# An eight-layer linear-attention encoder stage: states summed in column groups, attention in two row groups, and three additions on other engines

### What is the reference?

```python
def layer(h, p):
    q = phi((h @ wq + bq).reshape(b, s, H, DH))          # phi(t) = elu(t) + 1
    k = phi((h @ wk + bk).reshape(b, s, H, DH))
    v = (h @ wv + bv).reshape(b, s, H, DH)
    kv = jnp.einsum('bshd,bshm->bhdm', k, v)
    z = 1.0 / (jnp.einsum('bshd,bhd->bsh', q, k.sum(axis=1)) + 1e-06)
    att = jnp.einsum('bshd,bhdm,bsh->bshm', q, kv, z).reshape(b, s, d)
    h = h + att @ wo + bo
    h = _ln(h, g1, be1)
    y = jax.nn.gelu(h @ w1 + c1, approximate=False) @ w2 + c2
    return (_ln(h + y, g2, be2), None)
```

### What does the change do?

The state sum becomes four products per tile, one for each group of 32 features (four heads), each 128 tokens x 32 keys against 33 columns (32 values and a one); their results lie in four column groups of TensorE's array, and so on four groups of 32 partitions. Keys and values are stored in groups of 33 columns for that. Two groups of 32 features share a half, so the masked state has 64 + 8 columns instead of 128 + 16, and the attention product is made as two products with 64 rows of contraction each, into banks 5 and 6, which the feed-forward also uses. VectorE now makes the queries plus one, ahead of the key and value bias; the exponential of the queries waits for that bias addition. The two additions of bias columns (bo and c2) move from VectorE to GpSimd. The name by_four is a view of 32-column groups.

```diff
--- before.py
+++ after.py
@@ -515,7 +515,7 @@
 for _name, _width in LAYER.items():
     LAYER_AT[_name] = (sum(LAYER[n] for n in LAYER_AT), _width)
 LAYER_WIDTH = sum(LAYER.values())
-ST = P + H
+ST = P // 2 + H // 2
 
 
 def encoder_layouts(f, rows):
@@ -535,6 +535,8 @@
         "dram_layers": np.ascontiguousarray(np.stack(layers), dtype=np.float32),
         "own_head": np.ascontiguousarray(feature[:, None] // HD == feature[None, :] // HD, dtype=np.float32),
         "own_head16": np.ascontiguousarray(feature[:, None] // HD == np.arange(H)[None, :], dtype=np.float32),
+        "own_half": np.ascontiguousarray(feature[:, None] // HD % (H // 2) == np.concatenate(
+            [np.arange(P // 2) // HD, np.arange(H // 2)])[None, :], dtype=np.float32),
         "L2_final": np.concatenate([rows(f["L2_attn_gf"]), rows(f["L2_attn_bef"])], 1),
     }
 
@@ -3133,8 +3135,18 @@
 
 
 U2 = L2 * B
-KV = 2 * P + 1
+GROUP = 32 + 1
+KV = 8 * GROUP
 LOW, HIGH = slice(0, S), slice(S, 2 * S)
+
+
+def keys(kv):
+
+    return kv[:, 0:QT * 4 * GROUP].rearrange("p (g n) -> p g n", n=GROUP)[:, :, 0:32]
+
+
+def by_four(ap):
+    return ap[:, :].rearrange("p (g n) -> p g n", n=32)
 
 
 def layer_weights(k, u):
@@ -3175,17 +3187,26 @@
         kk, kv = k.sb(f"e2_k{u % 2}", [P, S]), k.sb(f"e2_kv{u % 2}", [P, QT * KV])
         T.wait_ge(k.sem("e2_qk"), u + 1)
         if u:
-            T.wait_ge(k.sem("e2_att"), u)
+            T.wait_ge(k.sem("e2_state"), u)
         for t in range(QT):
-            m = T.matmul(k.bank[2][:, 0:P + 1], kk[:, tile(t)], kv[:, t * KV + P:(t + 1) * KV],
-                         start=(t == 0), stop=(t == QT - 1))
+            for r in range(4):
+                m = T.matmul(k.bank[2][rows32(r), 0:GROUP], kk[:, t * P + 32 * r:t * P + 32 * (r + 1)],
+                             kv[:, (4 * QT + 4 * t + r) * GROUP:(4 * QT + 4 * t + r + 1) * GROUP],
+                             start=(t == 0), stop=(t == QT - 1), skip_group_check=True)
         m.then_inc(k.sem("e2_summed"), 1)
 
     def attend(u):
         q, state = k.sb(f"e2_q{u % 2}", [P, S]), k.sb("e2_state", [P, ST])
         T.wait_ge(k.sem("e2_state"), u + 1)
+        if u:
+            T.wait_ge(k.sem("e2_att"), u)
+        if u >= 2:
+            T.wait_ge(k.sem("e2_gelu"), 2 * (u - 1))
         for t in range(QT):
-            m = T.matmul(k.bank[2][:, P + 1 + t * ST:P + 1 + (t + 1) * ST], q[:, tile(t)], state[:, :], start=True, stop=True)
+            for half in range(2):
+                rows = slice(P // 2 * half, P // 2 * (half + 1))
+                m = T.matmul(k.bank[5 + half][:, t * ST:(t + 1) * ST], q[rows, tile(t)], state[rows, :], start=True, stop=True,
+                             skip_group_check=True)
         m.then_inc(k.sem("e2_attended"), 1)
 
     def turn_att(u):
@@ -3352,8 +3373,11 @@
         V.wait_ge(k.sem("e2_summed"), u + 1)
         if u:
             V.wait_ge(k.sem("e2_attended"), u)
-        v.count(V.tensor_tensor(state[:, 0:P], k.bank[2][:, 0:P], k.w["own_head"][:, :], ALU.mult))
-        V.tensor_scalar(state[:, P:ST], k.w["own_head16"][:, :], k.bank[2][:, P:P + 1], None,
+        own, half = k.w["own_half"], P // 2
+        v.count(V.tensor_tensor(state[:, 0:half].rearrange("p (r d) -> p r d", d=32),
+                                k.bank[2][:, 0:32].unsqueeze(1).broadcast_to([P, 2, 32]),
+                                own[:, 0:half].rearrange("p (r d) -> p r d", d=32), ALU.mult))
+        V.tensor_scalar(state[:, half:ST], own[:, half:ST], k.bank[2][:, 32:GROUP], None,
                         ALU.mult).then_inc(k.sem("e2_state"), 1)
 
     def add_bias(u):
@@ -3361,25 +3385,36 @@
         V.wait_ge(k.sem("e2_kv_made"), u + 1)
         if u % B == 0:
             V.wait_ge(k.sem("e2_prepared"), u // B + 1)
-        V.tensor_tensor(kv[:, :].rearrange("p (t n) -> p t n", t=QT)[:, :, 0:2 * P],
-                        k.bank[1][:, :].rearrange("p (t n) -> p t n", t=QT),
-                        w["bkv"].unsqueeze(1).broadcast_to([P, QT, 2 * P]), ALU.add).then_inc(k.sem("e2_kv"), 1)
+        V.tensor_tensor(kv[:, :].rearrange("p (s t g n) -> p s t g n", s=2, t=QT, n=GROUP)[:, :, :, :, 0:32],
+                        k.bank[1][:, :].rearrange("p (t s g n) -> p s t g n", t=QT, s=2, n=32),
+                        w["bkv"].rearrange("p (s g n) -> p s g n", s=2, n=32).unsqueeze(2).broadcast_to([P, 2, QT, 4, 32]),
+                        ALU.add).then_inc(k.sem("e2_kv"), 1)
 
     def divide(u):
         den, att = k.sb("e2_den", [P, QT * H]), k.sb("e2_att", [P, S])
-        sums = k.bank[2][:, P + 1:P + 1 + QT * ST].rearrange("p (t n) -> p t n", t=QT)
+        sums = k.banks[:, 5 * CH:7 * CH].rearrange("p (s n) -> p s n", s=2)
         V.wait_ge(k.sem("e2_attended"), u + 1)
-        v.count(V.tensor_scalar(den[:, :].rearrange("p (t h) -> p t h", t=QT), sums[:, :, P:ST], 1e-6, None, ALU.add))
+        v.count(V.tensor_scalar(den[:, :].rearrange("p (t s h) -> p s t h", t=QT, s=2),
+                                sums[:, :, 0:QT * ST].rearrange("p s (t n) -> p s t n", t=QT)[:, :, :, P // 2:ST], 1e-6,
+                                None, ALU.add))
         V.wait_ge(v.sem, v.n)
         v.count(V.reciprocal(den[:, :], den[:, :]))
         V.wait_ge(v.sem, v.n)
         if u:
             V.wait_ge(k.sem("e2_att_turned"), u)
         for t in range(QT):
-            m = V.tensor_tensor(att[:, tile(t)].rearrange("p (h d) -> p h d", d=HD),
-                                sums[:, t, 0:P].rearrange("p (h d) -> p h d", d=HD),
-                                den[:, t * H:(t + 1) * H].unsqueeze(2).broadcast_to([P, H, HD]), ALU.mult)
+            m = V.tensor_tensor(att[:, tile(t)].rearrange("p (s h d) -> p s h d", s=2, d=HD),
+                                sums[:, :, t * ST:t * ST + P // 2].rearrange("p s (h d) -> p s h d", d=HD),
+                                den[:, t * H:(t + 1) * H].rearrange("p (s h) -> p s h", s=2).unsqueeze(3).broadcast_to(
+                                    [P, 2, H // 2, HD]), ALU.mult)
         m.then_inc(k.sem("e2_att"), 1)
+
+    def lift_q(u):
+        w, q1 = layer_weights(k, u), k.sb("e2_q_plus", [P, S])
+        V.wait_ge(k.sem("e2_q_made"), u + 1)
+        if u % B == 0:
+            V.wait_ge(k.sem("e2_prepared"), u // B + 1)
+        v.count(V.tensor_scalar(q1[:, :], k.bank[0][:, LOW], w["bq1"], None, ALU.add))
 
     def map_q(u):
         q, exp_q, q1 = (k.sb(n, [P, S]) for n in (f"e2_q{u % 2}", "e2_exp_q", "e2_q_plus"))
@@ -3390,20 +3425,8 @@
         kk, exp_k, kv = k.sb(f"e2_k{u % 2}", [P, S]), k.sb("e2_exp_k", [P, S]), k.sb(f"e2_kv{u % 2}", [P, QT * KV])
         V.wait_ge(k.sem("e2_exp_k"), u + 1)
         V.wait_ge(k.sem("e2_kv"), u + 1)
-        V.scalar_tensor_tensor(out=tiles(kk[:, :]), in0=tiles(exp_k[:, :]), scalar=1.0,
-                               in1=kv[:, :].rearrange("p (t n) -> p t n", t=QT)[:, :, 0:P],
+        V.scalar_tensor_tensor(out=by_four(kk), in0=by_four(exp_k), scalar=1.0, in1=keys(kv),
                                op0=ALU.min, op1=ALU.max).then_inc(k.sem("e2_qk"), 1)
-
-    def add_bo(u):
-        V.tensor_scalar(k.sb(f"e2_h_bo{u % 2}", [P, S])[:, :], turned(k, u), layer_weights(k, u)["bo"], None,
-                        ALU.add).then_inc(k.sem("e2_h_bo"), 1)
-
-    def add_c2(u):
-        V.wait_ge(k.sem("e2_h1"), u + 1)
-        if u >= 2:
-            V.wait_ge(k.sem("e2_narrow"), u - 1)
-        V.tensor_scalar(k.sb(f"e2_h1_c2_{u % 2}", [P, S])[:, :], k.sb(f"e2_h1_{u % 2}", [P, S])[:, :],
-                        layer_weights(k, u)["c2"], None, ALU.add).then_inc(k.sem("e2_h1_c2"), 1)
 
     def left(c):
         return [k.sb(f"e2_left_{n}{c % 2}", [P, m]) for n, m in (("mean_var", TPC * 2), ("rstd", TPC), ("h", CH))]
@@ -3455,7 +3478,7 @@
         name_result_rows(k, s, 1)
         name_and_combine(k, s, 0)
     for n in range(2):
-        v.count(V.memset(k.sb(f"e2_kv{n}", [P, QT * KV])[:, :].rearrange("p (t n) -> p t n", t=QT)[:, :, 2 * P:KV], 1.0))
+        v.count(V.memset(k.sb(f"e2_kv{n}", [P, QT * KV])[:, :].rearrange("p (g n) -> p g n", n=GROUP)[:, :, 32:GROUP], 1.0))
     ln_stats(k, s, 0, s.results0 + 1 if s.after_routed else 0)
     ln_apply(k, s, 0)
     for g in range(LEAVE + 2 * NC):
@@ -3464,6 +3487,7 @@
         if s.after_routed and g < 2 * NC - 3 and g % 2:
             combine_first(k, s, g // 2 + 2)
         if g < U2:
+            lift_q(g)
             add_bias(g)
         if 1 <= g <= U2:
             divide(g - 1)
@@ -3473,12 +3497,8 @@
         if 3 <= g < U2 + 3:
             V.wait_ge(k.sem("e2_narrow"), g - 2)
             norm_stats(k, "e2_xn2", g - 3, k.bank[7])
-        if g < U2:
-            add_bo(g)
         if g == 0:
             enter(1)
-        if 2 <= g < U2 + 2:
-            add_c2(g - 2)
         if 1 <= g <= U2:
             V.wait_ge(k.sem("e2_out"), g)
             norm_stats(k, "e2_xn1", g - 1, k.bank[3][:, HIGH])
@@ -3513,24 +3533,16 @@
         A.wait_ge(k.sem("ln_turned"), n + 1)
```

(36 more changed lines are left out.)

### What did one profiled run look like?

The page is one execution under the profiler, slowest core; times in us unless marked ns, Lnnn a source line. Parts: engine busy times, 40 slices in busy tenths (PEclk is TensorE's granted clock), DMA queues, the critical chain, the costliest instruction groups (busy, mean ns, idle before and its releaser), DMA issues.

```text
span 3067.3 us, 67851 instructions
## 1 busy us (share of the span) xinstructions
PE 2538.4 (83%) x25429; PEld 2009.0 (65%) x25429; DVE 2108.8 (69%) x7745; ACT 1804.7 (59%) x3508; POOL 1184.5 (39%) x1634
## 2 busy tenths in 40 slices
PE   7889988669598785679589999999999967784786
PEld 4466665447376564446479999999999855562565
DVE  6667767854377834844588888888888886345877
ACT  5344436424254332446379999999999854452553
POOL 4200003557423755655652222222222336556412
PEclk9799999879798887789699999999999987896997
DMA  9900000015110143234100000000000001341000
GB/s 237 281 17 3 3 3 1 21 57 150 53 40 4 48 130 94 90 113 156 39 21 13 1 13 13 1 14 13 2 13 1 1 4 41 121 149 32 23 3 29
DMA packets 148390, 157.20 MB, mean 51 GB/s; under 512 B 15585, under 2 KB 123746, under 8 KB 148066
## 3 DMA queue, kind: packets, MB, share of 16 engines
q1 hardware_dynamic: 119618, 78.14, 9.6%
q0 software_dynamic: 28448, 74.71, 7.6%
HBM read 77.79 MB, written 75.01 MB: 50 GB/s over the span
## 4 chain that ended last, share of the span: by engine, by line
PE 42%; DVE 11%; ACT 3%; issue 2%; POOL 2%; DMA 1%; DVEq 0%; ACTq 0%; POOLq 0%
PE banks L3226 7%; PE banks L3241 7%; PE banks L3171 3%; PE banks L3207 2%; PE banks L3180 2%; PE banks L3188 2%; PE banks L3206 2%; PE banks L3164 2%; PE banks L3002 1%; PE banks L3003 1%; PE banks L3004 1%; PE banks L3013 1%; PE banks L3015 1%; POOL results L1439 1%; PE banks L2726 1%
## 5 line engine op out<-in xcount | busy, mean ns | idle before, releaser
L3323 POOL TENSOR_SCALAR shared_floats<-shared_floats 128x2 f32<-128x2 f32 x256 | 57.3, 224 | 658.9 <-DVE shared_floats L3314 658.7
L3241 PE MATMUL banks<-layer,shared_floats 128*128 128x128 f32 x2048 | 291.2, 275 | 0.0
L3241 PEld LDWEIGHTS banks<-layer,shared_floats 128*128 128x128 f32 x2048 | 258.8, 192 | 0.0
L3226 PE MATMUL banks<-shared_floats,layer 128*128 128x256 f32 x1024 | 246.2, 384 | 0.0
L3562 ACT ACTIVATE shared_floats<-banks,layer 128x256 f32<-128x256 f32 x512 | 210.4, 471 | 52.4 <-PE banks L3226 52.4
L3226 PEld LDWEIGHTS banks<-shared_floats,layer 128*128 128x128 f32 x1024 | 187.9, 194 | 21.0
L3325 POOL TENSOR_TENSOR shared_floats<-shared_floats,neg_half 128x2 f32<-128x2 f32 x256 | 183.3, 716 | 21.3
L1359 POOL DMA_INDIRECT results<-shared_floats,e_token_rows x160 | 155.0, 969 | 88.7 <-issue 48.2
L3335 DVE TENSOR_SCALAR shared_floats<-banks,shared_floats 128x128 f32<-128x128 f32 x512 | 185.8, 404 | 4.0 <-POOL shared_floats L3325 4.0
L244 PE MATMUL banks<-ident,xn 128*128 128x128 f32 x320 | 64.3, 335 | 139.3 <-issue 81.6
L2131 DVE TENSOR_REDUCE shared_floats<-banks 128x2 f32<-128x512 f32 (+3 forms) x256 | 110.7, 485 | 94.8 <-PE banks L1995 93.5
(11 more groups left out here) (398 smaller groups left out, 7991.5 us busy)
## 6 DMA issues: line engine op xcount, KB each, us to landing
bins<-zero SPq DMA_DIRECT2D x1, 18176.0 KB, 69.9
bins<-layer SPq DMA_DIRECT2D x16, 650.0 KB, 12.9
shared_floats<-bins SPq DMA_DIRECT2D x32, 325.0 KB, 4.4
expert_weights<-in_dram_experts SPq DMA_DIRECT2D x32, 312.0 KB, 3.0
results<-results SPq DMA_DIRECT2D x32, 256.0 KB, 3.1
layer<-in_dram_layers SPq DMA_DIRECT2D x8, 902.0 KB, 4.5
results<-zero SPq DMA_DIRECT2D x1, 4096.0 KB, 16.1
bins<-xn,f_bin_row POOLq DMA_INDIRECT x256, 2.3
```

Of the source, the lines that this page charges most:

```text
L3226: m = T.matmul(k.bank[5 + half][:, part], w["w1"][:, tile(n)], h1[:, :], start=True, stop=True)
L3241: m = T.matmul(to, hidden[:, n * S + t * P:n * S + (t + 1) * P], w["w2"][:, tile(n)], start=False, stop=(n == NF - 1), skip_group_check=True)
```

### How long did it take before?

| | |
|---|---|
| time, median of 3 runs | 3078.66 us (3073.93 to 3081.14) |
| the profiled execution, its own time | 3068.79 us |
| its span in the profile | 3067.3 us |
| TensorE (PE) busy | 2538.4 us, 83% |
| VectorE (DVE) busy | 2108.8 us, 69% |
| ScalarE (ACT) busy | 1804.7 us, 59% |
| GpSimd (POOL) busy | 1184.5 us, 39% |
| mean granted TensorE clock | 0.906 |
| 1700 to 2300 us (inside the encoder), VectorE busy | 488.92 us of 600 |

### What happened to the run time?

The edit cost 1.2% of the run time.

| | before | after |
|---|---|---|
| time, median | 3078.41 us | 3116.67 us |
| ratio | 1 | 1.0118, 95% interval 1.0098 to 1.0139 |
| span of the profiled execution | 3067.3 us | 3120.7 us |
| 1700 to 2300 us: TensorE busy | 598.64 | 598.84 |
| 1700 to 2300 us: VectorE busy | 488.92 | 471.43 |

The account below looks back on a forecast made before the run. ScalarE was expected to become the limit once TensorE also got shorter. 0.37 us less over 126 units makes 47 us, and 3078.66 less 47 gave 3032 us, between 3005 and 3078, with 0.83 for faster.

Parts of the forecast that it names:

- what narrower products save on TensorE: TensorE's passes stay but get narrower: about 0.3 us less per unit for the state sums, 0.2 for the attention product.
- The row that the forecast had used: Profile row of 64 matmuls of similar form, 0.77 us together, from which the state sums' 0.3 us saving was estimated.
- ScalarE as the limit: With TensorE shorter, ScalarE's nearly closed part limits the unit; dropping its 0.47 us activation saves 0.37 us per unit.
- the way in which the forecast thought that it might end slower: ScalarE's 1.28 us table load starts only after VectorE's bias addition: 0.55 us more per unit, 3150 us; slower given 0.13.
- GpSimd's two additions: Two 128x256 additions on GpSimd, guided by 726 ns; the second fits before the down projection with little to spare.

### Why was the prediction wrong?

**What was forecast.** 47 us faster: 0.37 us less in each of 126 turns, by taking an activation of 0.47 us out of ScalarE's turn (0.1 us of it overlapped), with TensorE's turn getting 0.5 us shorter too. Measured: 38 us slower, ratio 1.0118 (1.0098 to 1.0139). A turn is the work on one sequence in one layer, 16 turns are a layer, and the encoder has eight layers.

**The main cause.** TensorE sets the pace of the encoder (598.64 of 600 us busy in its middle), and its work in a turn became longer, not shorter: a turn grew from 7.53 to 7.79 us, a layer of 16 turns from 120.4 to 124.7. With the two product forms alone a layer took the same 124.7 us; with the attention product made whole again in the changed kernel it took 120.6, and the kernel 3090 instead of 3117 us. The attention product in two groups of 64 rows is the main cause: the stage lost 24.0 of its 36.5 extra us when only that was undone. The two halves of the change nearly add up: the product forms alone made the kernel 23.2 us slower (3102.29), the moves between engines alone 13.8 (3092.84), and all together 38.3.

**The step that failed first: what narrower products save on TensorE.** 0.3 us less was forecast for the sums and 0.2 for the attention product. The sums in four column groups did take 0.19 us less, but the sums started 0.10 us later behind the product ahead of them, and the query projection behind them took 0.11 more: nothing is left, and with the sums whole again a layer took 124.5 us against 124.7. The attention product took 0.11 us more instead of 0.2 less, and cost 0.10 ahead of it and 0.06 behind. The row that the forecast had used (64 instructions with 32 columns of weights in 0.77 us, which it read as 64 products; they are 32 float32 products) was a long run of one form; here a form lasts 16 or 8 instructions and is entered and left in every turn. For the 0.2 us of the attention product no row had been named. At both entries the weight load sits idle for 0.33 us with no engine to wait for, where loads of an unchanged form start under the product ahead of them. That fits a drain of the array at a change of form. The Trainium skill's page "TensorEngine Tiling (Array Packing)", section "Key Properties", says just that: changing the tiling mode drains the engine. The trace agrees, with 0.10 us ahead of each changed form and 0.06 to 0.11 behind it; it shows these gaps, not the drain itself.

**Why two row groups do not halve the time.** The halves do overlap: with one of them left out, what remained took 0.59 us where both had taken 0.60, and a layer 124.6 us where it had taken 124.7. But an instruction of 64 rows and 72 columns comes only every 0.11 us within its group, and a whole one of 144 columns every 0.12: half the columns, and hardly a shorter step. The next load of a group starts only 0.05 us into the product ahead of it. At the pace of the wide products (0.21 us for 256 columns) 72 columns take 0.06 us, an estimate, so that is near their end. Loads of whole products start at once with the product ahead. Whether the load really waits for the product, or each load of 128 columns needs its 0.11 us, these runs do not tell apart. The Trainium skill's page "TensorE: Matmul & The Clock Gate", section "Part 3: Packing small matmuls — row/col tiling", states that a weight load is pulled ahead of products in flight where its row group does not conflict with theirs, or where it goes to the background weight buffer; of what overlaps it lists only the case in which the row group differs. The trace agrees with that list in the 64-row form, where a group's next load starts 0.05 us into its product. It differs in the whole form, and there the measurement decides: a load started at 2006.17, 0.01 us after a product on the same 128 rows.

**The step that failed second: ScalarE as the limit.** The forecast took ScalarE's packed row of instructions (one starting 0.04 us after the other ended) as nearly closed, so that ScalarE would limit the turn once TensorE was shorter, and its whole sum was the 0.37 us taken off ScalarE. That term measured nothing: with the moves alone, which take that activation away, a layer took 120.4 us, exactly as before. The row was not closed either: ahead of Gelu ScalarE waited 0.39 us a turn for TensorE, 31.0 us in the 600 us in the middle of the stage. Whether ScalarE would have limited a turn with a shorter TensorE stays open, as no run made TensorE shorter. TensorE's short stop ahead of the output projection is a round trip: its own transposes end, the copy starts 0.04 us later, the projection 0.06 after the copy. Only those 0.04 us and the copy itself (0.37 us) are ScalarE's. What was freed on it turned into waits for TensorE (with the moves alone 0.26 us a turn ahead of the copy of the transposed input). A densely packed engine need not be a second limit: whether it is shows at the hand-over that TensorE waits for.

**The part that was not looked at: the ends of the stage.** With the moves alone the kernel took 3092.84 us, ratio 1.0042 (1.0026 to 1.0059). In the profiled execution 13.1 of the stage's 15.5 extra us lie in the first 16 turns (148.9 us against 140.1) and the last 13 (114.9 against 110.6). There VectorE also combines the results of the stage ahead or finishes the sequences, and is behind with its bias additions. Before, the exponential of the queries needed none of them. Now it waits for one: with only the queries plus one moved to VectorE and that wait added, ScalarE's exponential of the queries waited for the bias addition for 38.0 us in a stretch of 140 us (before, that of the keys for 20.4), the ends took 145.9 and 115.8 us, and the kernel 3098.66 us, ratio 1.0078 (1.0048 to 1.0109). Whether the 0.47 us of added work on VectorE or the wait itself weighs more was not separated, nor what the granted clock adds (0.93 in the first 16 turns with the moves alone, 0.96 before; 1.00 in the last 13 of both).

**What held.** The table load did not wait for the bias addition: after the change it starts at 2005.52 us, the addition at 2005.80, and the exponential follows the load at once. So the way in which the forecast thought that it might end slower, a load starting only after that addition, is not the way in which it did. GpSimd's two additions, 0.94 and 0.93 us long, end at 2005.95, ahead of the down projection at 2006.29, and cost the turn nothing in the middle of the stage.

### What carries over to other kernels?

Before splitting a product by rows or columns of the array, count how often the form is entered: here each entry and exit together cost 0.16 to 0.21 us, about as much as the narrower sums saved. Two row groups of one float32 product, with as many columns streamed in all, gained nothing: a step of 72 columns took 0.11 us where one of 144 took 0.12. Where one engine is busy nearly throughout, look at what little it waits for and follow that back; if it leads to the engine's own earlier work, relieving the engine between gains nothing. And read a stage's first and last turns by themselves when an operation gets a new wait: the middle hides it.

### What did the runs show of the hardware that was not expected?

- A change of array form cost 0.09 to 0.10 us ahead of it and 0.05 to 0.11 us behind it at a granted clock of 1.00, in the changed kernel and in the three in which the moves, the sums or the attention product were put back.
- GpSimd took 0.94 us for adding a column of values to 128x256 floats; VectorE took 0.32 to 0.35 us for the same. The forecast had gone by 726 ns, GpSimd's time in another stage for combining two full tiles of that size, and that was too low a guide.
- VectorE's small multiply of the mask by the state's last column was longer in some turns of the kernels in which GpSimd makes the additions. With the moves alone, from 1500 to 1640 us, and below it the same group of the same kernel from 1700 to 2300 us:

```profile
L3356 DVE TENSOR_SCALAR shared_floats<-own_head,banks 128x16 f32<-128x16 f32 x15 | 4.6, 309 | 0.0
```

```profile
L3356 DVE TENSOR_SCALAR shared_floats<-own_head,banks 128x16 f32<-128x16 f32 x79 | 18.2, 231 | 0.0
```

  The kernel before has 231 ns in both stretches. In the changed kernel the multiply (8 columns) took 341 ns in the middle of the stage, where it took 227 ns with all three additions back on the engines of before. That it runs during a GpSimd addition is not enough: with the moves alone the multiply at 2009.31 us lies within the addition from 2008.93 to 2009.87 and took 0.23 us, while in the changed kernel one at 2004.26, within the addition that began at 2004.11, took 0.34. What makes the difference is open. It is off the limiting path here.
